# A selective-scan stage on eight cores: the Bx multiply moved from GpSimd to VectorE, in one piece per state, behind the scan of the pair before

## The edit

`prep` multiplies on VectorE with one instruction of 128x2048 for each state, where GpSimd had four of 128x512. And `prep` of the next pair now stands behind the scan of this pair in program order, where it stood ahead of it. The Exp, the DMA, the buffers, the scan and the sum on TensorE are the same.

```diff
-                    for i in range(TC):
-                        t0, t1 = i * TQ, (i + 1) * TQ
-                        self.op("gpsimd", [bBcbH[pj][half_n], bU], [bBxb],
-                                lambda v, t0=t0, t1=t1, half_n=half_n, bce=bce, Bxb=Bxb:
-                                v.tensor_tensor(
-                                    out=Bxb[:, half_n * T + t0:half_n * T + t1],
-                                    in0=ub[:, t0:t1],
-                                    in1=bce[:, half_n * T + t0:half_n * T + t1], op=ALU.mult))
+                    self.op("vector", [bBcbH[pj][half_n], bU], [bBxb],
+                            lambda v, half_n=half_n, bce=bce, Bxb=Bxb:
+                            v.tensor_tensor(
+                                out=Bxb[:, half_n * T:(half_n + 1) * T],
+                                in0=ub[:],
+                                in1=bce[:, half_n * T:(half_n + 1) * T], op=ALU.mult))
 
             prep(0)
             for j in range(NPAIR):
                 pj = j % 2
                 Ab, Bxb, bAb, bBxb = A2[pj], Bx2[pj], bA2[pj], bBx2[pj]
-                if j + 1 < NPAIR:
-                    prep(j + 1)
                 s2, bS = s22[pj], bS2[pj]
                 alias_tt = [bT1, bT2] if pj == 1 else []
                 self.op("vector", [bAb, bBxb], [bS] + alias_tt,
                         lambda v, Ab=Ab, Bxb=Bxb, s2=s2: v.tensor_tensor_scan(
                             out=s2[:], data0=Ab[:], data1=Bxb[:],
                             initial=0.0, op0=ALU.mult, op1=ALU.add))
+                if j + 1 < NPAIR:
+                    prep(j + 1)
```

## The computation

```python
# D = 1024 channels, N = 16 states, T = 2048 steps, per batch entry
dt     = softplus(dt_param @ W_dt.T + b_dt) + 1e-05            # (T, D)
A_disc = exp(-exp(A_log)[None, None] * dt[..., None])          # (T, D, N)
Bx     = Bp[:, :, None, :] * dt[..., None] * xs[..., None]     # (T, D, N)
def step(s, inp):
    A_t, Bx_t = inp
    s = A_t * s + Bx_t
    return (s, s.sum(-1))                                      # sum over the states
y = C * ssum + D_param * xs
```

## Baseline

| | before |
|---|---|
| time of the runs, median of 2 (lowest to highest) | 11518.35 us (11418.31 to 11618.4) |
| profiled execution: its own time | 11134.89 us |
| profiled execution: span of the slowest core (of 8: 10987.0 to 11133.4) | 11133.4 us |
| TensorE busy in the span | 8385.1 us (75%) |
| VectorE busy | 3104.9 us (28%) |
| GpSimd busy | 2787.5 us (25%) |
| ScalarE busy | 1476.8 us (13%) |
| the 64 scans (line 806), busy | 597.2 us, 9331 ns each |
| the 512 multiplies on GpSimd (line 792), busy | 1012.8 us, 1983 ns each |
| first scan starts, last scan starts | 480.8 us, 1873.5 us |

### Profiler output for the unedited kernel

The page is one execution under the profiler, slowest core; times in us unless marked ns, Lnnn a source line. Parts: engine busy times, 40 slices in busy tenths (PEclk is TensorE's granted clock), DMA queues, the critical chain, the costliest instruction groups (busy, mean ns, idle before and its releaser), DMA issues.

```text
span 11133.4 us, 100447 instructions; the slowest of 8 cores (10987.0 to 11133.4 us)
## 1 busy us (share of the span) xinstructions
PE 8385.1 (75%) x34398; PEld 3447.7 (31%) x35040; DVE 3104.9 (28%) x3685; ACT 1476.8 (13%) x2043; POOL 2787.5 (25%) x3869
## 2 busy tenths in 40 slices
PE   3444444689989789998945557849989897898997
PEld 1111111233333333343412112313334333333332
DVE  3244454322222222222242124232222212222221
ACT  1122221101010111010110231111011011010100
POOL 0367675112121122222100002322122221221211
PEclk9766676899999899999977658979999988999997
DMA  3311113435354444444310005764354543444533
GB/s 100 100 49 55 51 53 85 86 60 72 50 78 59 92 61 60 76 61 73 56 61 23 15 8 80 111 123 66 53 76 61 76 61 76 70 67 61 76 46 83
DMA packets 544519, 743.58 MB, mean 67 GB/s; under 512 B 64430, under 2 KB 396468, under 8 KB 541980
## 3 DMA queue, kind: packets, MB, share of 16 engines
q0 software_dynamic: 483104, 539.68, 32.5%
q1 hardware_dynamic: 60924, 197.43, 5.4%
HBM read 1204.97 MB, written 67.17 MB: 114 GB/s over the span
## 4 chain that ended last, share of the span: by engine, by line
PE 56%; DMA 14%; POOLq 9%; DVE 6%; issue 5%; POOL 5%; ACT 3%; DVEq 1%; SPq 0%; ACTq 0%
PE pb L1082 18%; PE pb L1038 16%; PE pb L1055 15%; POOLq L172 9%; DMA arena<-wdT 4%; DMA arena<-w 2%; DMA arena<-wuT 2%; POOL arena L1007 2%; POOL arena L996 2%; PE pb L1236 1%; DMA arena<-scr_x 1%; PE pb L1365 1%; DVEq L172 1%; DMA arena<-scr_z 1%; PE pb L1438 1%
## 5 line engine op out<-in xcount | busy, mean ns | idle before, releaser
L1038 PE MATMUL pb<-arena 128*128 128x512 bf16 x9032 | 2285.2, 395 | 237.6 <-DMA arena<-wuT 165.3
L1055 PE MATMUL pb<-arena 128*128 128x512 bf16 x9024 | 2231.9, 389 | 66.2 <-DVE arena L1022 54.2
L1082 PE MATMUL pb<-arena 128*128 128x512 bf16 x9036 | 2055.2, 382 | 76.3 <-DVE arena L1070 37.9
L1070 DVE TENSOR_TENSOR arena<-arena,pb 128x512 bf16<-128x512 bf16 x1152 | 793.1, 688 | 3630.8 <-PE pb L1055 3624.4
L1066 ACT ACTIVATE arena<-pb 128x512 bf16<-128x512 f32 x1152 | 688.1, 597 | 5928.7 <-PE pb L1038 5720.6
L1038 PEld LDWEIGHTS pb<-arena 128*128 128x128 bf16 x9216 | 880.9, 101 | 1532.1 <-issue 679.6
L1055 PEld LDWEIGHTS pb<-arena 128*128 128x128 bf16 x9216 | 917.2, 100 | 1219.4 <-issue 230.4
L1082 PEld LDWEIGHTS pb<-arena 128*128 128x128 bf16 x9216 | 877.4, 98 | 1254.1 <-issue 294.6
L813 PE MATMUL pb<-arena 128*128 128x512 f32 x1024 | 598.2, 748 | 742.9 <-DVE arena L806 742.9
L792 POOL TENSOR_TENSOR arena<-arena 128x512 f32<-128x512 f32 x512 | 1012.8, 1983 | 505.0 <-DMA arena<-scr_b 275.7
L996 POOL DMA_DIRECT2D arena<-wgT x1024 | 603.4, 589 | 2062.8 <-PE pb L1038 1216.4
(11 more groups left out here) (150 smaller groups left out, 3384.4 us busy)
## 6 DMA issues: line engine op xcount, KB each, us to landing
arena<-wgT POOLq DMA_DIRECT2D x1024, 128.0 KB, 6.0
arena<-wuT POOLq DMA_DIRECT2D x1024, 128.0 KB, 6.2
arena<-wdT POOLq DMA_DIRECT2D x512, 256.0 KB, 10.0
arena<-scr_b SPq DMA_DIRECT2D x128, 512.0 KB
scr_x<-arena SPq DMA_DIRECT2D x64, 512.0 KB
arena<-scr_x SPq DMA_DIRECT2D x64, 512.0 KB
arena<-w POOLq DMA_DIRECT2D x256, 128.0 KB, 4.9
arena<-w POOLq DMA_DIRECT2D x128, 256.0 KB, 5.4
```

Of the source, the lines that this page charges most:

```text
L1038: ii = t.matmul(out=self.pb[kg][:, 0:TQ], lhsT=wguq[pp][:, cin * IQ + icl * NP: cin * IQ + (icl + 1) * NP], rhs=self.xnb(cin, t0h + q0, t0 ...
L1055: ii = t.matmul(out=self.pb[ku][:, 0:TQ], lhsT=wguq[pp][:, (DC + cin) * IQ + icl * NP: (DC + cin) * IQ + (icl + 1) * NP], rhs=rhs, start=( ...
L1070: lambda v, ic=ic, ku=ku, q=q, sgb=sgb, hbf=hbf: v.tensor_tensor(out=hbf[:, (ic * self.TCH + q) * TQ: (ic * self.TCH + q + 1) * TQ], in0=s ...
L1082: ii = t.matmul(out=self.pb[kd][:, 0:TQ], lhsT=wd_region[:, ic * D + hc * NP: ic * D + (hc + 1) * NP], rhs=hbf[:, (ic * self.TCH + q) * TQ ...
```

## A guess before measuring

VectorE's work was taken to bound each pair in the recurrence: seven periods save 30 us a block, its head 5, eight blocks 280, the cold start 5. From 11,518 us, 285 less gives 11,230 us, range 11,060 to 11,340.

## Measured

The kernel now needs 3.3% less time.

| | before | after |
|---|---|---|
| median (lowest to highest) | 11513.45 us (11105.77 to 11708.57), 10 runs | 10916.96 us (10806.78 to 11712.61), 12 runs |
| ratio of after to before | 1 | 0.9669, 95% interval 0.9584 to 0.9754 |
| profiled execution, span of the slowest core | 11133.4 us | 10804.9 us |
| VectorE busy / GpSimd busy | 3104.9 / 2787.5 us | 3351.4 / 1774.1 us |
| first scan starts, last scan starts | 480.8, 1873.5 us | 466.6, 1562.0 us |

A forecast was written before the change was run, and what follows sets the result against it.

The forecast's parts named there:

- The two engines work in turn, not side by side: In the recurrence, GpSimd stands still while VectorE scans; one multiply of 512 lasts 9.28 us instead of 1.09.
- Two multiplies of 2.29 us, a scan of 8.69 us, 13.6 us a pair: In the recurrence, a pair all on VectorE, with 0.3 us for gaps, takes 4.3 us less than 17.9.
- The head of a block: A block's first scan, which waited 9.88 us for GpSimd, will wait about 4.7 us, 5 us less.
- the cold start: At the start of the first block, some 5 us more are saved.
- The tail of a block doesn't change: The tail of each block in the recurrence keeps its time.
- The sum: Eight blocks save 8 * 35 = 280 us and the first block's start some 5 more: 285 us.
- The other three parts of the kernel: The parts outside the recurrence, most of the time, don't change.
- The broadcast of B as the limit: In the recurrence, 1 MB a pair at no more than 57 GB/s: 18.4 us a pair, about 11,545 us; thought unlikely.

## Looking back

### Why the prediction was right, and where it was off

**The main cause of the measured outcome.** In the kernel before, GpSimd's multiply and VectorE's scan could not run side by side but for about 0.5 us, because both read SBUF and the scan has two inputs there. So a pair of states cost nearly the sum of the two engines' work, 17.97 us: 9.8 us for eight multiplies and their gaps, and 8.2 us for which a multiply stood still during the scan of 8.69 us. The change replaces the slower engine's eight multiplies by two on VectorE (4.65 us), which cost almost no parallelism, as there was almost none to lose; a pair costs 13.35 us. Shown by one edit of the kernel before: with the scan's second input taken from PSUM, and all of GpSimd's work still in place, the time from scan to scan fell to 9.78 us and no multiply lasted over 1.10 us; with it taken from one SBUF column, repeated, that time stayed at 17.97 us and one multiply during each scan lasted 9.27 us. The Trainium skill says this in "SBUF — State Buffer", "Who interferes with whom": a VectorE instruction with two SBUF inputs contends with a GpSimd instruction that reads SBUF. These two runs agree.

**"The two engines work in turn, not side by side": right, but for about 0.5 us a scan.** It was read from one row of GpSimd, a multiply of 9.28 us among others of 1.09, as long as the scan beside it. The row alone could also have been a wait for a buffer; the two runs just named rule that out.

**Two multiplies of 2.29 us, a scan of 8.69 us, 13.6 us a pair: right, 0.25 us too high.** The multiplies measured 2.28 us, the scan 8.69 us. The prediction added 0.3 us for gaps, of which under 0.1 us is left (13.35 us is 4.65 + 8.69 us). Together with 17.9 us for a pair that took 17.97 us before, the gain per pair was put at 4.3 us and is 4.62 us, over 56 periods 18 us more in all. This is the term that was mis-sized.

**The head of a block, 5 us less, and the cold start 5 us: right.** From the memset to the first scan it was 9.9 us and is 4.8 us; in the first block it was 14.6 us and is 4.8 us.

**"The tail of a block doesn't change": right.** From the last scan's end to the next block's memset the seven tails take 36.4 us in the mean before and 36.0 us after. The first one alone fell by more, from 36.4 to 35.2 us, and others grew; on one and the same core the means are 36.1 and 36.0 us.

**The sum.** 285 us were predicted, and the last scan starts 311.6 us earlier. Of these, 258.5 us come from the 56 periods between scans (240 us predicted), 45.4 us from the heads of the blocks (45 predicted), 3 us from the tails, and 4.5 us lie ahead of the recurrence, where the slowest core of one kernel was earlier than that of the other. The other three parts of the kernel differ by 17 us, predicted as nothing.

The time itself hit less well than these steps. The median after, 10,917 us, is below the range of 11,060 to 11,340 us. The forecast was taken from a median of two runs, 11,518 us, while the profiled execution of the kernel before took 11,135 us and that of the kernel after 10,807 us, 2.9% less; so about 2 of the 5.2% between the medians are the spread of the runs and not the change. Taken as a ratio, 11,230 of 11,518 us is 0.975, just inside the interval of the measured 0.9669 (0.9584 to 0.9754), and 0.9669 * 11,518 is 11,137 us, in the range.

**The broadcast of B as the limit: did not happen.** The DMA engines moved 57 GB/s before and 68 GB/s after in the first 147 us of the recurrence, and nothing on VectorE waited for it. With the scan's input from PSUM they moved 80 GB/s in that stretch and kept up with a pair every 9.78 us, 1 MB each time.

**What of the change did the work.** With the engine changed first, the engine brings 3.1 us a pair (17.97 to 14.87) and the one long piece then 1.5 us. With the long piece first, on GpSimd and in the new order, it brings 2.0 us (17.97 to 15.93) and the engine then 2.6 us. The new order brings nothing: with the old one a pair takes 13.37 us, and from the first block's memset to the last scan it is even 10 us shorter (1090.5 against 1100.4 us). The prediction didn't part these.

### What to carry to other kernels

Before counting on two engines to overlap, look in the timeline for an instruction that is longer than others of its kind by about the length of what the other engine does beside it: most of its busy time is then a wait. Where GpSimd reads SBUF and VectorE's instruction has two inputs there, as this multiply and this scan do, add their times, and give the work to the engine that does it faster. With one input from PSUM instead, they did run side by side here, which was worth more than the change itself (9.78 against 13.35 us a pair), though this run computed with a constant there and a real product in PSUM would have to fit and be written.

### What the runs showed of the hardware that was not expected

- The turns aren't whole instructions on GpSimd's side. A multiply that waits out a scan of 8.69 us is 8.18 us longer (11.99 against 3.81, and 9.27 against 1.09), so 0.5 us of its own work passes beside the scan. "SBUF — State Buffer" of the Trainium skill, "Who interferes with whom", says of VectorE's 2-port modes that the engine that issues first has the shared ports for the whole instruction and the other fully blocks. For the scan with two SBUF inputs the rows here differ a little: the block is about 0.5 us shorter than the instruction that it waits for.
- An SBUF input that is one column, repeated, keeps GpSimd out just as a full row of 4,096 does (one multiply lasts 9.27 us beside the scan in both).
- GpSimd's multiply of fp32 by bf16 takes 1.09 us for 512 and 3.81 us for 2,048 elements, VectorE's 0.69 and 2.28 us. Per element the two differ by (3.81 - 1.09) / (2.28 - 0.69) = 1.7.
